# Two pipelined attention loops: what ScalarE does between exponentials, router logits through SBUF, and a new split of the turned groups

### Which function is being tuned?

```
x = x + jnp.tanh(g_xattn[0]) * _L0_xattn_ref(_layernorm(x), ctx, ctx, mask, ...)
x = x + jnp.tanh(g_ffn[0])   * _L0_ffn_ref(_layernorm(x), ...)     # 64 experts, top 6
x = x + jnp.tanh(g_xattn[1]) * _L1_xattn_ref(_layernorm(x), ctx, ctx, fside, ...)
x = x + jnp.tanh(g_ffn[1])   * _L1_ffn_ref(_layernorm(x), ...)     # 8 experts
# attention, per head
scores = jnp.einsum('bhqd,bhkd->bhqk', qh, kh) / jnp.sqrt(jnp.float32(DK))   # + bias in layer 1
attn = jax.nn.softmax(jnp.where(mask, scores, NEG), axis=-1)
out = jnp.einsum('bhqk,bhkd->bhqd', attn, vh)  ->  out @ w_o.T
# router
scores = jax.nn.softmax(xf @ gate_w.T, axis=-1);  _, idx = jax.lax.top_k(scores + gate_b, K)
```

### What does the change do?

- ScalarE: between exponentials 1 and 2 only keys and queries of the next batch are kept (keep_queries). Values, a new copy of the logits to SBUF (keep_logits) and the router exponential come after exponential 3, between the copies of turned groups 1 and 2.
- Turned groups 0 and 3 are kept by VectorE and 1 and 2 by ScalarE, in both layers; the copy of group 3 of the batch before stands on VectorE between the minima of groups 1 and 2.
- The second norm is transposed one step sooner, and so are the logits; the maximum is taken from SBUF; the small router buffers are four deep.
- Layer 0: GpSimd makes the shares and adds the gate bias, and VectorE writes its choice straight to its column of selall (GpSimd copied it there before).
- Layer 1: the router's last two operations on VectorE move one step later and stand between the turn-back and the residual.

keep_turned is called by minima(i) for group 3; two set-up semaphores are replaced, and the deeper buffers declared. The diff, cut to its core:

```diff
+            def small_transposes(i, k):
+
+                u = k % 2
+                if on(i, 1) is not None:
+                    pe.wait_ge(ev.q_kept, on(i, 1) + 1)
+                if on(i, 2) is not None:
+                    transpose_x(on(i, 2), u)
+                if on(i, -2) is not None:
+                    transpose_x2(on(i, -2), (k + 2) % 4)
+
+            def small_products(i, k):
+
+                w = (k + 1) % 2
+                if on(i, 0) is not None:
+                    pe.wait_ge(ev.v_kept, on(i, 0) + 1)
+                if on(i, -4) is not None:
+                    pe.wait_ge(ev.logits_kept, on(i, -4) + 1)
+                if on(i, -3) is not None:
+                    pe.wait_ge(ev.xT2c, on(i, -3) + 1)
+                if on(i, 1) is not None:
+                    project(on(i, 1), w)
+                if on(i, -3) is not None:
+                    logits(on(i, -3), w)
+
             def step(i, k):
                 u, w = k % 2, (k + 1) % 2
                 here, before, after = on(i, 0), on(i, -1), on(i, 1)
                 if before is not None:
                     turn(before, 3)
-                if on(i, -4) is not None:
-                    pe.wait_ge(ev.xT2c, on(i, -4) + 1)
-                if after is not None:
-                    project(after, w)
-                if on(i, -4) is not None:
-                    logits(on(i, -4), u)
+                small_products(i, k)
                 if before is not None:
                     values(before, (k + 3) % 4, 0)
                     values(before, (k + 3) % 4, 1)
@@ -526,13 +537,7 @@
                     turn(here, 1)
                 if after is not None:
                     biases(after, w, 1)
-                    used(pe, ev.v_kept, after + 1)
-                if on(i, -4) is not None:
-                    pe.wait_ge(ev.rexp, on(i, -4) + 1)
-                if on(i, 2) is not None:
-                    transpose_x(on(i, 2), u)
-                if on(i, -3) is not None:
-                    transpose_x2(on(i, -3), (k + 1) % 4)
+                small_transposes(i, k)
                 if here is not None:
                     turn(here, 2)
                 if after is not None:
@@ -547,25 +552,24 @@
 
         @block.scalar
         def _(act):
-            def keep_projections(b, u, v):
+            def keep_queries(b, u, logits):
 
                 act.wait_ge(ev.qkv, b + 1)
-                if on_logits(b) is not None:
-                    act.wait_ge(ev.negmax, on_logits(b) + 1)
+                if logits is not None:
+                    act.wait_ge(ev.logits, logits + 1)
...
+            def keep_values(b, v):
+
                 used(act, ev.pv, G * (b - 3))
...
+            def keep_logits(b, v):
+                act.wait_ge(ev.logits, b + 1)
+                used(act, ev.rexp, b - 3)
+                used(act, ev.negmax, b - 3)
+                nc.scalar.activation(t.lg[:, v, 0:sc_w], lg_ps, ACT.Copy).then_inc(ev.logits_kept, 1)
+
+            def router_exp(b, v):
                 act.wait_ge(ev.negmax, b + 1)
-                used(act, ev.payload, b - 1)
+                used(act, ev.payload, b - 3)
                 if L == 0:
-                    used(act, ev.shares, b - 1)
-                nc.scalar.activation(t.ex[:, u, 0:sc_w], lg_ps, ACT.Exp, bias=t.negmax[:, u, :],
-                                     accum_out=t.exsum[:, u, :]).then_inc(ev.rexp, 1)
+                    used(act, ev.shares, b - 3)
+                nc.scalar.activation(t.ex[:, v, 0:sc_w], t.lg[:, v, 0:sc_w], ACT.Exp, bias=t.negmax[:, v, :],
+                                     accum_out=t.exsum[:, v, :]).then_inc(ev.rexp, 1)
 
             def step(i, k):
                 u, w = k % 2, (k + 1) % 2
-                here = on(i, 0)
-                if L == 0 and on(i, -1) is not None:
-                    keep_turned(on(i, -1), 3)
+                here, after = on(i, 0), on(i, 1)
                 if here is not None:
                     exponentials(here, 0)
                     exponentials(here, 1)
-                if on(i, 1) is not None:
-                    keep_projections(on(i, 1), w, (k + 1) % 4)
-                if on(i, -4) is not None:
-                    router_exp(on(i, -4), u)
+                if after is not None:
+                    keep_queries(after, w, on(i, -3))
                 if here is not None:
                     exponentials(here, 2)
                     exponentials(here, 3)
-                    keep_turned(here, 2)
-                if on(i, -3) is not None:
-                    act.wait_ge(ev.xT2, on(i, -3) + 1)
+                    keep_turned(here, 1)
+                if on(i, -2) is not None:
+                    act.wait_ge(ev.xT2, on(i, -2) + 1)
                 if on(i, 2) is not None:
                     copy_x(on(i, 2), u)
+                if on(i, -2) is not None:
+                    copy_x2(on(i, -2), u)
+                if after is not None:
+                    keep_values(after, (k + 1) % 4)
                 if on(i, -3) is not None:
-                    copy_x2(on(i, -3), w)
+                    keep_logits(on(i, -3), (k + 1) % 4)
+                if on(i, -4) is not None:
+                    router_exp(on(i, -4), k)
+                if here is not None:
+                    keep_turned(here, 2)
 
...
-            def keep_choice(p, u, v):
-
-                pool.wait_ge(ev.sel, p + 1)
-                nc.gpsimd.tensor_tensor(t.payload[:, v, D:D + E0], t.ex[:, u, :],
-                                        t.exrec[:, u, :].broadcast_to([128, E0]), ALU.mult).then_inc(ev.shares, 1)
-                dst = t.selall[:, :, p:p + 1] if isinstance(p, int) else t.selall[:, :, bass.ds(p, 1)]
-                nc.gpsimd.tensor_copy(dst.rearrange("p e o -> p (e o)"), t.sel[:, u, :]).then_inc(ev.sel_kept, 1)
+            def router_shares(p, v):
+
+                pool.wait_ge(ev.v4, p + 1)
+                Apart.wait(pool, ev.rows_stored, 16 * (p - 3))
+                nc.gpsimd.tensor_tensor(t.payload[:, v, D:D + E0], t.ex[:, v, :],
+                                        t.exrec[:, v, :].broadcast_to([128, E0]), ALU.mult).then_inc(ev.shares, 1)
+                pool.wait_ge(ev.shares, p + 1)
+                used(pool, ev.sel, p)
+                nc.gpsimd.tensor_tensor(t.biased[:], t.payload[:, v, D:D + E0], t.gb[:], ALU.add).then_inc(ev.biased, 1)
...
-                if L == 0 and on(i, -4) is not None:
-                    keep_xT(on(i, -4), u)
+                if L == 0 and not draining(i) and on(i, -5) is not None:
+                    router_shares(on(i, -5), (k + 3) % 4)
+                if not draining(i) and on(i, -2) is not None:
+                    rstd(on(i, -2), u, 1, ev.stats2, ev.p2, (k + 2) % 4)
+                if L == 0 and on(i, -3) is not None:
+                    keep_xT(on(i, -3), w)
...
+            def router_max(p, v):
+
+                dve.wait_ge(ev.logits_kept, p + 1)
+                used(dve, ev.rexp, p - 3)
+                ve.tensor_reduce(t.negmax[:, v, :], t.lg[:, v, 0:sc_w], AX.X, ALU.max, negate=True).then_inc(ev.negmax, 1)
...
+            def chosen0(p):
+
+                dst = t.selall[:, :, p:p + 1] if isinstance(p, int) else t.selall[:, :, bass.ds(p, 1)]
+                return dst.rearrange("p e o -> p (e o)")
+
+            def choose0(p, c):
                 c.settle()
-                used(dve, ev.sel_kept, p - 1)
-                ve.tensor_tensor(t.sel[:, u, :], t.marked[:], t.biased[:], ALU.not_equal).then_inc(ev.sel, 1)
...
+            def minima(i):
+
+                here, before = on(i, 0), on(i, -1)
+                if here is not None:
+                    head_min(here, 0)
+                    head_min(here, 1)
+                if before is not None:
+                    keep_turned(before, 3)
+                if here is not None:
+                    head_min(here, 2)
+                    head_min(here, 3)
 
...
                 if s5 is not None:
-                    number0(chosen, w, (k + 3) % 4, s5)
-                if s4 is not None:
-                    router_invert(routed, u, s4)
+                    number0(chosen, (k + 3) % 4)
                 if s1 is not None:
                     residual(before, w)
-                if s4 is not None:
-                    if isinstance(i, int) and i == 4:
-                        dve.wait_ge(t.rest_loaded, t.rest_count)
-                    biased0(routed, u, k, s4)
-                if s1 is not None:
-                    stats2(before, w, s1)
-                for c in (s0, s1, s4, s5):
+                    first_stats2(before, s1)
+                    last_stats(w, 1, ev.stats2, s1)
+                if routed is not None:
+                    router_invert(routed, k)
+                for c in (s0, s1, s5):
                     if c is not None:
                         c.end()
                 if draining(i, 1) and routed is not None:
...
-                here, before = on(i, 0), on(i, -1)
```

(82 more changed lines are left out.)

46 lines of the change are left out of this document (18 added, 28 removed).

### What did one profiled run look like?

How to read it: one execution, slowest core, us unless ns; L and a number is a source line. 1 busy time by engine, 2 the same in 40 slices (tenths; PEclk the granted TensorE clock), 3 DMA queues, 4 the chain that set the end, 5 groups by cost and what they waited for, 6 DMA issues and landing times. The chain is left out here.

```text
span 923.6 us, 23611 instructions
## 1 busy us (share of the span) xinstructions
PE 714.9 (77%) x6259; PEld 490.8 (53%) x6259; DVE 687.4 (74%) x2193; ACT 471.5 (51%) x1686; POOL 614.0 (66%) x1113
## 2 busy tenths in 40 slices
PE   3898999999856889449999999999910389979770
PEld 1565666666533666325666666666610256657550
DVE  3787999999976664138999999999869756775334
ACT  2886888888841221035777777777700033333220
POOL 4888666667652677367888888888310476777772
PEclk9999999999977999679999999999955589999895
DMA  6212222222213333043344443443200226665668
GB/s 162 81 47 73 78 76 76 76 80 78 92 53 108 103 108 105 8 126 109 128 145 145 144 139 124 130 136 128 82 14 0 79 54 165 183 167 165 167 190 233
DMA packets 98730, 100.61 MB, mean 109 GB/s; under 512 B 24510, under 2 KB 76076, under 8 KB 98658
## 3 DMA queue, kind: packets, MB, share of 16 engines
q1 hardware_dynamic: 88306, 88.25, 31.0%
q0 software_dynamic: 6656, 9.66, 3.7%
q10 hardware_dynamic: 3696, 1.84, 0.7%
HBM read 60.84 MB, written 44.17 MB: 114 GB/s over the span
## 5 line engine op out<-in xcount | busy, mean ns | idle before, releaser
L574 ACT ACTIVATE P<-bank,mx 128x120 f32<-128x120 f32 x1024 | 276.6, 429 | 69.5 <-DVE mx L876 69.5
L473 PE MATMUL bank<-ident,P 128*120 128x128 f32 x1024 | 167.4, 286 | 28.2 <-ACT P L574 23.9
L473 PEld LDWEIGHTS bank<-ident,P 128*120 128x120 f32 x1024 | 106.2, 138 | 116.9 <-issue 71.7
L876 DVE TENSOR_REDUCE mx<-bank 128x4 f32<-128x480 f32 x256 | 150.3, 649 | 20.5 <-PE bank L455 17.2
L1754 POOL DMA_INDIRECT xg<-token_rows,tokens x64 | 66.9, 1046 | 62.5 <-DVE tokens L1808 43.6
L446 PE MATMUL bank<-bp,identr 128*128 128x480 f32 x256 | 87.3, 427 | 0.0
L1764 POOL DMA_INDIRECT expert_sums<-y,sum_rows x64 | 71.4, 1115 | 22.7 <-issue 19.2
L491 PE MATMUL bank<-PT,Vb 120*32 120x128 f32 x2048 | 82.4, 279 | 5.1 <-DVE PT L884 4.5
L676 POOL TENSOR_TENSOR Km<-Kf,kmask 128x480 f32<-128x480 f32 x64 | 63.1, 986 | 27.8 <-ACT Kf L558 27.0
L641 POOL TENSOR_TENSOR rstd<-rs,minus_half 128x1 f32<-128x1 f32 x128 | 72.7, 568 | 10.7
L455 PE MATMUL bank<-Km,qf 32*128 32x480 f32 x512 | 71.3, 626 | 3.0 <-POOL Km L676 2.9
(11 more groups left out here) (230 smaller groups left out, 1669.1 us busy)
## 6 DMA issues: line engine op xcount, KB each, us to landing
expert_sums<-zeros SPq DMA_DIRECT2D x32, 512.0 KB, 3.5
choice_rows<-zeros SPq DMA_DIRECT2D x32, 384.0 KB, 2.4
yrows<-choice_rows SPq DMA_DIRECT2D x32, 384.0 KB, 3.1
XT<-expert_sums SPq DMA_DIRECT2D x16, 512.0 KB, 6.5
XS<-expert_sums SPq DMA_DIRECT2D x16, 512.0 KB, 6.5
w<-in_w13T SPq DMA_DIRECT2D x8, 704.0 KB, 4.2
token_rows<-payload SPq DMA_DIRECT2D x32, 128.0 KB, 1.7
ctx<-in_ctxT SPq DMA_DIRECT2D x64, 60.0 KB, 2.1
```

Source lines behind the costliest of these rows:

```text
L473: mm = nc.tensor.transpose(TB[r % 2][0:KV, S * j:S * j + S], t.P[:, r, j, :], t.ident[:])
L574: e = nc.scalar.activation(t.P[:, r, j, :], heads(SC[r])[:, j, :], ACT.Exp, bias=t.mx[:, G * r + j:G * r + j + 1], scale=-1.0)
L876: ve.tensor_reduce(t.mx[:, G * r:G * r + G], heads(SC[r]), AX.X, ALU.min).then_inc(ev.mins, 1)
```

### How long did it take before?

| | |
|---|---|
| median of 3 runs | 929.65 us (922.31 to 930.83) |
| profiled execution | 925.4 us, span 923.6 us |
| PE, DVE, POOL, ACT busy | 714.9, 687.4, 614.0, 471.5 us (77, 74, 66, 51%) |
| layer 0 attention loop | about 20 to 270 us of the span |
| layer 1 attention loop | about 440 to 680 us of the span |

### Did it help?

Slower: a run takes 0.88% more time than it did.

The changed kernel took 936.7 us (median of 23 runs, 932.33 to 943.65) against 929.9 us for the kernel before on the same chips (median of 23, 922.31 to 933.7). The ratio is 1.0088, 95% interval 1.0066 to 1.0110: slower by 0.9%, where 917.5 us was forecast.

What follows compares the result with a forecast made beforehand. VectorE's fixed order, with GpSimd close behind in layer 1, was taken to set the step. Savings of 3 us in layer 0 and 9 us in layer 1, off 929.65, gave 917.5 us, range 904 to 932.

Steps and rivals of the forecast that it cites:

- the sum itself: Whole kernel: 3 us less in layer 0 and 9 us less in layer 1, each over 30 steps, 12 us in all.
- the gain in layer 1: Layer 1: VectorE work worth 0.45 us a step leaves the stretch before the minima; about 0.3 us had, 9 us over 30 steps.
- Layer 0's steady step: Layer 0, residual to residual: 7.47 us a step before, expected 0.1 us shorter, 3 us over 30 steps.
- the bare wait of half a microsecond for the projection: Layer 0, VectorE before the residual: a wait of about 0.7 us loses its filling; some 0.4 us return as idle time.
- The mis-sized term: Layer 1: the router's two VectorE operations move from before the minima into the projection's wait, 0.45 us a step.
- ScalarE's run of copies: Rival: ScalarE's seven copies between last exponential and next minimum outlast a 2 us gap; layer 0 loses 0.4 us a step; slower 0.12.
- the strided column: Rival: VectorE's choice written to a strided column costs more; layer 0 loses 0.4 us a step; slower 0.12.
- The 940 us named for them: Whole kernel: time if either rival, longer ScalarE copies or costlier strided writes, costs layer 0 0.4 us a step; slower 0.12.

### Why was the prediction wrong?

The forecast was 12 us less: in layer 0 a step shorter by 0.1 us, in layer 1 by 0.3, times 30 each. It was slower by 6.8 us in the median, 936.7 against 929.9.

Two steps failed. The first was the sum itself: it priced steady steps only, multiplied, and put the filling and draining of the pipelines at nothing without a reason; in the traces the first eight steps of layer 0 and the drains of both layers grew by 13.8 us. The second was the gain in layer 1, 9 us, of which 1.1 came. The main cause of the measured slowdown lies where the pipeline of layer 0 is not steady. The change takes two chains through GpSimd that did not wait for it before: the sum of share and gate bias, which VectorE's top-8 needs, and the rows of the second norm, which TensorE turns a step sooner. GpSimd works in order, and in the first eight steps its queue also holds masks, tile numbers and clearing for later stages. VectorE waited 3.6 us there and TensorE 8.5 us, and the stretch took 70.7 us instead of 63.9. With part of that set-up work moved to the end of the loop it took 61.7 us, while the same move in the kernel before brought 63.9 to 59.6: by these traces 4.7 of the 6.8 us came from this meeting. With the bias sum alone back on VectorE it took 66.9 us. The split between the two chains rests on that one run; the sooner turn alone was not isolated. It is seen by itself in the first three of the eight steps: they took 1.9 us longer than before with the set-up work moved and without, TensorE waited 3.9 us for its rows there, and VectorE for no bias sum.

The medians of whole runs do not confirm that share. The move took the changed kernel from 936.7 to 929.9 us and the kernel before from 931.8 to 924.6, so it gained as much where there was no such meeting. Each of the two gains is uncertain by some 4 us, so the medians do not exclude it either. For it speaks that the start repeats: it took 70.7 to 71.6 us in the four traces that have it as the change left it, and 61.7 in both with the work moved. What the medians do show is that three mends together (the set-up work moved, the gate bias of the drain back on VectorE, the column of scores written later in layer 1) take the kernel from 936.7 to 928.2 us, so that the slowdown lies in these three places or in what they touch.

TensorE's clock fell in the same stretch. In one of these eight steps, 9.8 us long, the granted clock was 0.58 from 65 to 70 us and 0.74 from 70 to 75 us (2.4 GHz is 1, 1.2 GHz is 0.5), after TensorE had been busy 2.92 of the 5 us before; the kernel before stayed at 1.00 until 80 us. The windows of the changed kernel (stretch, its length, busy us of TensorE's matmuls and weight loads, VectorE, ScalarE, GpSimd, then the clock):

```profile
60.00:65.00 5.00, 2.92 (x39) 1.88 (x32) 3.38 (x14) 3.97 (x17) 4.26 (x14) 1.00 0.26 93
65.00:70.00 5.00, 4.29 (x19) 1.93 (x18) 2.86 (x10) 1.42 (x7) 3.94 (x12) 0.58 0.08 26
```

With the set-up work moved, the clock was 1.00 over the whole stretch. What the lower clock added to the 6.8 us was not taken apart; it went away together with the waits.

In the drain of layer 0, where one batch after another goes through the router alone, every trip is exposed: 14.9 us from the last residual to the last numbering instead of 9.8. With the gate bias added by VectorE there again it was 12.3 us, though the median of the whole kernel did not move (936.9 us). Of the 2.5 us that are left, the choice written as a strided column takes 0.2 us in each of four rounds (0.44 instead of 0.23 us) and a longer wait for ScalarE in one round 0.6; the rest was not taken apart. The drain of layer 1 grew by 1.9 us; no run took that apart.

Layer 0's steady step was right as far as it went: 7.47 to 7.37 us, with the bare wait of half a microsecond for the projection as expected. The step in which the loop branches back was not thought of; it grew from 7.6 to 7.9 us and took the gain back.

Layer 1's gain, forecast at 9 us, was 1.1. The mis-sized term is the one that let the router's two operations fill the wait for the projection at the durations they had elsewhere (0.22 and 0.17 us). Beside the residual they run next to GpSimd's product of keys and mask, and the small copy took 0.81 us at the median. The timeline of the changed kernel shows who held it:

```profile
561.75 0.98 POOL L690 TENSOR_TENSOR Km<-Kf,kmask 128x480 f32<-128x480 f32 x1
561.96 0.81 DVE L981 COPY scores<-payload 128x8 f32 x1
562.68 0.34 DVE L931 SCALAR_TENSOR_TENSOR X<-bank,gate,X 128x128 f32 x1
```

A copy of 8 columns lasts until GpSimd's 480 columns are done, and the residual behind it starts only as it ends. So it was in 17 of 18 steps between 500 and 650 us: each of these copies took 0.75 to 0.83 us and ended 0.03 us behind the product. In the kernel before another operation stood beside that product, the copy of a turned group out of PSUM, and it was not stretched: it took 0.71 us and ended 0.2 us ahead of the product. The small copy came later and took 0.17 us:

```profile
562.32 0.98 POOL L676 TENSOR_TENSOR Km<-Kf,kmask 128x480 f32<-128x480 f32 x1
562.38 0.71 DVE L884 TENSOR_SCALAR PT<-bank,kept 120x512 f32<-120x512 f32 x1
...
564.84 0.17 DVE L966 COPY scores<-payload 128x8 f32 x1
```

With the column of scores written ahead of the minima instead, steps without a collision took 7.55 us and steps with one 8.2, on average 7.87 us against 8.04 after and 8.17 before: the 0.3 us a step that were forecast. In the trace this gave 1.6 us over layer 1, in the median of the whole kernel 5 (931.6 instead of 936.7 us). The Trainium skill, page SBUF — State Buffer, section Who interferes with whom, says that VectorE and GpSimd share one pair of ports under an exclusive lock, so that the later instruction is blocked to the end of the earlier one. By the same section of the Trainium skill this holds for VectorE instructions in a two-port mode, which a copy inside SBUF can enter, and for those with two SBUF inputs. The trace agrees in the ends: the copy's at 562.77 us lies 0.04 us behind the product's at 562.73, both taken from rounded rows. In which mode the copy ran no run shows. Whether GpSimd's queue allows a steady step much below 7.9 us was not settled.

A second loss in layer 1 was not foreseen: the rows are stored a step later, and in 2 steps between 500 and 650 us GpSimd waited 3.0 us in all for a store to land; those steps took 9.1 and 9.3 us. The kernel before has no such wait there.

The rivals named in the forecast: ScalarE's run of copies was harmless, as the exponentials waited for the minima (9.2 us in 8 places, 120 to 180 us) and not the minima for it; the strided column cost 0.2 us a round in the drain and nothing in an ordinary step of layer 0 (0.40 us, against 0.38 to 0.49 before). The 940 us named for them lie near the measured time by luck: layer 0's steady steps lost nothing.

What stays open: in the two profiled executions the stretches that the change touches add up to 13 us, while the medians differ by 6.8 and the fastest runs by 10.0 us. The single mends show the same gap: a drain shorter by 2.6 us in the trace did not show in the median. Stages whose code is unchanged lasted 4.7 us longer in the one trace of the changed kernel, 3.7 of them in the experts of layer 0. That stage scatters by more than this: in two variants that differ from the changed kernel only in layer 1 it took 146.9 and 147.1 us instead of 154.9, with the same code before it. So these 3.7 us cannot be laid to the change, and a difference of a few microseconds between single executions says nothing unless its stretch is known.

### What carries over to other kernels?

Price a change to a pipeline in three places: the steady step, the fill and the drain. Work handed to an engine that is idle in the steady step may stand there behind one-time set-up work, or be exposed at full latency when the pipeline empties. A small operation moved into another's wait costs what it costs beside its new neighbours: look at what GpSimd runs at that moment, because VectorE's 0.2 us copy can last until the neighbour ends (0.81 us here), and take the critical operation behind it along. And compare stretches as well as totals: here the same edit gained as much in the control as in the changed kernel, and only the traces of the stretch told the two apart.

### What did the runs show of the hardware?

- How long a small operation of VectorE took was set by its neighbour and not by its size: a tensor_scalar of 8 columns took 0.38 us when it began 0.3 us ahead of GpSimd's product and 0.95 us when it began 0.06 us behind it, in the same loop of the same kernel, and alternated from step to step. A copy of 512 columns out of PSUM beside the same product took 0.71 us, with no such stretching.
- The step in which the loop branches back was longer than the others, and by how much changed with the order of the work: one step in four was longer by 0.1 us in layer 0 and 0.45 in layer 1 before, by 0.55 and mostly 0.08 after, with the same number of batches per turn of the loop. What decides it was not tried.
- Four buffers were nearly enough for row stores of some 1.7 us in the changed kernel (3.0 us of waiting in 2 steps, 500 to 650 us): with the rows written some 3 us later against the residual, GpSimd waited 34.1 us in 15 steps for stores, and a step rose from 8.0 to 9.6 us.
